# Two transformer layers on one core: all four heads' scores ahead of all four causal masks

## The edit

In layer 1 the scores of all four heads are issued first, with the waits for the earlier exponentials of both halves among them, and the four masks behind them. The signal for the first two heads comes with the second mask and that for the other two with the fourth. Layer 0 is as it was. No instruction of an engine is added or removed.

```diff
                                 head = slice(32 * hh, 32 * hh + 32)
                                 last = mm(ps[:, hh, q0:SEQ], k_st[head, own, g, kb * P:(kb + 1) * P],
                                           q_st[head, own, g, q0:SEQ], start=True, stop=not layer)
-                            if layer:
-                                for hh in (2 * half, 2 * half + 1):
-                                    last = mm(ps[:, hh, q0:q0 + P], future[:], identb[:], start=False, stop=True)
-                            last.then_inc(sems["scores_full"], 1)
+                            if not layer:
+                                last.then_inc(sems["scores_full"], 1)
+                        if layer:
+                            for hh in range(GH):
+                                last = mm(ps[:, hh, q0:q0 + P], future[:], identb[:], start=False, stop=True)
+                                if hh % 2:
+                                    last.then_inc(sems["scores_full"], 1)
```

## The program it belongs to

```python
scale = 1.0 / jnp.sqrt(jnp.asarray(head_dim, q.dtype))
scores = jnp.einsum('bqhd,bkhd->bhqk', q, kr) * scale
causal = jnp.tril(jnp.ones((seqlen, seqlen), dtype=bool))
scores = jnp.where(causal[None, None], scores, -jnp.inf)
probs = jax.nn.softmax(scores, axis=-1)
y = jnp.einsum('bhqk,bkhd->bqhd', probs, vr).reshape(bsz, seqlen, dim)
...
for e in range(N_EXPERTS):
    h = jax.nn.silu(xt @ ew1[e].T) * (xt @ ew3[e].T)
    y = y + ge[:, e:e + 1] * (h @ ew2[e].T)
```

## Baseline

| | |
|---|---|
| time, median of 3 runs | 1026.93 us (1019.56 to 1027.75) |
| profiled execution | 1024.52 us, its span 1022.5 us |
| PE busy | 909.9 us (89%) |
| DVE busy | 697.2 us (68%) |
| ACT busy | 571.7 us (56%) |
| POOL busy | 159.3 us (16%) |
| mean granted TensorE clock | 0.975 |
| layer 1 exponentials wait for the masks (L1074) | 99.5 us, 98 times |
| layer 1 rounds | from 516.6 to 961.8 us |

### One profiled run, no edit

One profiled execution on the slowest core, in us unless ns is written; L12 is line 12 of the kernel. 1 busy time (PEld: TensorE's weight loads), 2 busy tenths in 40 slices (PEclk: granted clock), 3 DMA queues, 4 the chain that ended last, 5 costly groups with the idle time before them and its releaser, 6 DMA issues. The chain is left out here.

```text
span 1022.5 us, 18144 instructions
## 1 busy us (share of the span) xinstructions
PE 909.9 (89%) x6651; PEld 437.6 (43%) x6651; DVE 697.2 (68%) x2088; ACT 571.7 (56%) x833; POOL 159.3 (16%) x132
## 2 busy tenths in 40 slices
PE   6687899899998998998989899899999899899965
PEld 2112234434344343443544535454544445355443
DVE  5765475666756766668567666777778786857576
ACT  2486866566666666667556364464646455555411
POOL 1100002113021030210201202111102020112110
PEclk9699999999999999999999979999999999999988
DMA  7120222211222112220230402204040404031200
GB/s 251 53 76 8 83 84 84 94 47 38 94 83 94 48 37 94 84 93 1 65 113 17 160 1 71 85 17 140 17 141 16 141 2 155 2 107 39 74 1 23
DMA packets 51735, 72.36 MB, mean 71 GB/s; under 512 B 3284, under 2 KB 49148, under 8 KB 49340
## 3 DMA queue, kind: packets, MB, share of 16 engines
q1 hardware_dynamic: 51356, 69.71, 20.9%
q10 hardware_dynamic: 288, 1.45, 0.4%
HBM read 53.90 MB, written 17.26 MB: 70 GB/s over the span
## 5 line engine op out<-in xcount | busy, mean ns | idle before, releaser
L482 ACT ACTIVATE prob<-ps 128x1024 f32<-128x1024 f32 (+3 forms) x512 | 423.8, 863 | 211.4 <-PE ps L1070 111.1
L1088 PE MATMUL ps<-prob,vals 128*32 128x512 f32 (+3 forms) x2048 | 236.9, 535 | 4.6 <-DVE o_sb L793 2.9
L1070 PE MATMUL ps<-q_st,k_st 32*128 32x512 f16 (+3 forms) x1024 | 145.6, 349 | 26.1 <-ACT prob L482 19.0
L893 DVE SCALAR_TENSOR_TENSOR work<-work,ps 128x512 f32<-128x512 f32 x136 | 93.3, 686 | 101.8 <-ACT work L537 101.1
L537 ACT ACTIVATE work<-ps 128x512 f32<-128x512 f32 x136 | 81.3, 598 | 135.5 <-PE ps L1211 133.5
L1232 PEld LDWEIGHTS ps<-down,work 128*128 128x128 f32 x1088 | 141.5, 194 | 19.1 <-issue 2.7
L1232 PE MATMUL ps<-down,work 128*128 128x128 f32 x1088 | 144.9, 279 | 0.9 <-POOL work L450 0.9
L1209 PE MATMUL ps<-f_hi,up_hi 128*128 128x512 f16 x272 | 106.0, 390 | 20.1 <-DVE x_mix L824 9.1
L450 POOL TENSOR_TENSOR work<-work 128x512 f32<-128x512 f32 x56 | 74.0, 1322 | 317.4 <-DVE work L899 299.1
L1070 PEld LDWEIGHTS ps<-q_st,k_st 32*128 32x128 f16 x1024 | 40.6, 91 | 180.7 <-ACT prob L482 103.6
L450 POOL TENSOR_TENSOR work<-work,gate_cols 128x512 f32<-128x512 f32 x50 | 65.4, 1308 | 271.8 <-DVE work L899 271.8
(11 more groups left out here) (179 smaller groups left out, 932.6 us busy)
## 6 DMA issues: line engine op xcount, KB each, us to landing
k_st<-k_rows SPq DMA_DIRECT2D x16, 512.0 KB, 4.0
q_st<-q_rows SPq DMA_DIRECT2D x16, 512.0 KB, 3.8
work<-g_rows SPq DMA_DIRECT2D x4, 2048.0 KB, 7.7
gate_cols<-g_rows SPq DMA_DIRECT2D x4, 2048.0 KB, 7.3
work<-g_rows SPq DMA_DIRECT2D x4, 1536.0 KB, 6.6
gate_cols<-g_rows SPq DMA_DIRECT2D x3, 1536.0 KB, 6.7
k_rows<-khi SPq DMA_DIRECT2D x32, 128.0 KB, 2.4
q_rows<-qhi SPq DMA_DIRECT2D x32, 128.0 KB, 3.4
```

The costliest lines, as they stand in the source:

```text
L482: A(prob[:, j % 3, 2 * half:2 * half + 2, q0:SEQ], ps[:, 2 * half:2 * half + 2, q0:SEQ], ACT.Exp, scale=SCORE_SCALE[layer]).then_inc(sems[ ...
L893: V.scalar_tensor_tensor(u[:, k % 2, :], th[:, k % 2, :], 1.0, ps[:, AB, :], ALU.add, ALU.mult).then_inc(a_read, 1)
L1070: last = mm(ps[:, hh, q0:SEQ], k_st[head, own, g, kb * P:(kb + 1) * P], q_st[head, own, g, q0:SEQ], start=True, stop=not layer)
L1088: last = mm(ps[32 * hh:32 * hh + 32, OB, q0:SEQ], vh, prob[:, j % 3, hh, q0:SEQ], start=kb == 0, stop=kb == NT - 1)
```

## A guess before measuring

The prediction took layer 1 to be bound by TensorE's in-order stream: 44 us freed less 18 us of losses gives 26 us net, so 1001 us, with 986 to 1014 us for 8 in 10.

## Measured

The edit hardly moved the run time (-0.48%).

| | before | changed |
|---|---|---|
| time, median of 20 runs | 1026.02 us (1016.42 to 1031.14) | 1018.87 us (1011.48 to 1022.73) |
| ratio | 1 | 0.9952, 95% interval 0.993 to 0.9973 |
| span of the profiled execution | 1022.5 us | 1017.8 us |
| PE busy | 909.9 us | 884.5 us |
| mean granted TensorE clock | 0.975 | 0.971 |

The kernel is faster by half a per cent, about 5 us by the ratio and 7 by the medians. The forecast was 25 us.

What follows compares the result with a forecast made beforehand.

Steps and rivals of the forecast that it cites:

- The saving in TensorE's hold: Layer 1's rounds: a 512-wide round holds TensorE 0.57 us instead of 0.98; over all four widths about 44 us less.
- the forecast's own sum: A round after the change: its four scores plus two mask pairs of 0.12 us; 0.10 us is lost at each turn back.
- The step that failed is the subtraction of losses: From the 44 us freed in layer 1, 18 us of waiting were taken off, leaving 26 us.
- the first three rounds of a sequence: They run ahead of waits for the tokens, their transpose and the normed sum, which the saving lengthens: about 9 us lost.
- late exponentials: At 22 waits of the scores, 0.55 us follows instead of 0.44 and ScalarE idles: some 6 us more lost.
- waits on VectorE: New TensorE waits in layer 1 on the nearer VectorE: perhaps 3 us lost.
- The busy share: Layer 1, 516 to 962 us: TensorE busy 415.3 of 446.0 us, VectorE 322.6, ScalarE 241.3, so TensorE's stream binds.
- the forecast's slow case: Nearly every round waits for earlier exponentials, bubbles eat all 44 us, clock stays 0.92: about 1038 us; slower by over 1%: 0.03.

## Afterwards

### Why the prediction was wrong

The main cause of the small gain is that the paths through VectorE and ScalarE were almost as long as TensorE's, although TensorE was busy 93% of layer 1's rounds, so that most of its freed time turned into waiting. The change frees some 43 us of it. A kernel that leaves out the masks and issues two products of their shape ahead of a round's scores has nearly the same TensorE work (some 47 us freed), and its heads' signals wait for no more than before: it gained only about 13 us (1008.5 against 1021.2 us). One without masks or such products, with some 75 us freed, gained 16. Some 2 to 5 us more went, as far as the runs tell, because the change puts all four masks behind the wait for the second exponential of the round before: with four such products ahead of the scores instead, which holds TensorE longer, the kernel took 0.9899 of the time before, the changed one 0.9952.

The traces of the kernel before and of the changed one show the hand-over. In each, the fourth sequence was followed back from the next one's first score to its own, at each step to what released the instruction or to the one ahead of it (releasers are inferred from semaphore events). Before, this chain of 52.5 us lies 37.6 us on TensorE, 10.2 on VectorE and 3.0 on ScalarE. After, of 51.7 us, it lies 27.3 on TensorE, 14.5 on VectorE and 4.5 on ScalarE, and 5.4 us are time for which the trace shows neither work nor a wait (1.7 before).

- **The saving in TensorE's hold was right.** It was forecast that a 512-wide round falls from 0.98 to 0.57 us and that 128 rounds save 44 us. In the changed trace four scores start at 752.21 and the masks at 752.54, and rounds in which nothing waits save 0.42, 0.37, 0.31 and 0.24 us by width, some 43 us in all. The saving of the 384-wide rounds was put at 0.39 us; by the forecast's own sum (0.27 for two scores, 0.10 for the turn) it is 0.37 at most, as measured.
- **The step that failed is the subtraction of losses.** It was said that the first three rounds of a sequence lose 9 us, late exponentials 6 and waits on VectorE 3, together 18 of 44. The loss is 36 to 38 of 43. The waits listed before the change were taken as a measure of how much slack there was. They only tell where TensorE already stood idle; a chain of another engine that ended just before TensorE came had no row at all. In the first round of a sequence the work behind the masks moved from 0.98 to 0.90 us after the start, then waited for VectorE's copy of o_sb. On the mean of four sequences, rounds 1-2, 4-6, 9-10 and 13-16 freed 3.95 us a sequence and took 0.94 us longer in sum; rounds 3, 7-8 and 11-12 freed 1.41 and brought 1.74.
- **The busy share misled.** From the first mask to the last the stretch got 8.8 us shorter, TensorE's busy time fell 25.9 us, and idle time took the other 17.1. In the regular sequences the time per sequence fell from 52.5 to 51.7 us with 5.4 us freed, and even with no masks at all it stayed at 51.0 to 51.3.
- **It isn't VectorE alone either.** With 25 us of its work taken out of the kernel before (its busy time fell from 697.2 to 671.8 us), the gain was 0.5% (0.995, 0.9911 to 0.9988), and the same in the changed kernel gave 0.9913 of before. The relief of TensorE brought a fifth to a third of its size where no masks stood behind the wait, that of VectorE about a fifth. This fits an end that passes from engine to engine; ScalarE was not tried.
- **The price of late exponentials was named and too small.** It was said that 0.55 us follow such a wait instead of 0.44 and that this costs 6 us more with the idle time of ScalarE. The waits of the scores for the exponentials rose from 22 (6.5 us) to 34 (16.1 us). Late waits were taken as fixed in number, but a faster TensorE comes early to more of them, and where a wait falls among the scores the exponentials can resume later: in one place at 747.75 instead of 747.45 us, and the round's whole saving was gone.
- **The signal's tie is not the cost; the work behind the wait is the likelier one.** In kernels that leave out the masks and issue products of their shape ahead of the wait, tying the signal cost 1 us or nothing with two of them (0.9872 against 0.9868 of before). With four, so that TensorE was held longer than in the changed kernel (0.64 against 0.56 us in a 512-wide round), the tied kernel still took 0.9899 (0.9858 to 0.994) of before, where the changed one took 0.9952 (0.993 to 0.9973). At the other end, the kernel before with both waits ahead of all scores, which frees nothing, took 1.0182 (1.0131 to 1.0232).
- **The clock is a small part of it.** The granted clock of the stretch was 0.98 before and 0.97 after, where the forecast's slow case had 0.92 throughout. In the kernels that freed TensorE without masks behind the wait it took more: the four executions without masks had a mean clock of 0.965, those of the kernel before beside them 0.976. At the same clock, 0.972, the one took 1003.0 and the other 1025.3 us; at 0.968 the kernel with two products ahead took 1009.8 and the kernel before 1028.4. So at equal clock some 22 of 75 us and 14 to 20 of 47 arrive, still well under half. That the freed time is itself what lowers the clock was not tried.

What stays open is how the 34 us lost whatever the order divide among the single joins. No run took the exponentials' own work away, so ScalarE's share in them was not tried. The kernels with two products ahead beat the changed one clear of the intervals (0.9829 to 0.9916 against 0.993 to 0.9973), but they also hold TensorE some 5 us less; with four ahead, which sets that right, the intervals overlap at their edges (0.9858 to 0.994), and the medians put the difference at 2 us, the ratios at 5.

The reordering's gain fits the Trainium skill, page TensorEngine Tiling (Array Packing), section Key Properties: changing the tiling mode drains TensorE, and different tiles work in parallel. The trace agrees: masks on all 128 rows held TensorE 0.22 us ahead of 32-row scores and 0.12 ahead of other 128-row work, and four 32-row scores took 0.33 us, two 0.32.

### What to carry to other kernels

When several in-order streams are woven by a fixed plan, neither the 93% busy share of an engine nor a short list of its waits says what its time is worth. Mark for each stretch which join follows the freed time and how early the other engine is there; time freed just ahead of a join that is already met closely is worth nothing. And when independent products are grouped to save turns, keep off the far side of a wait what needn't be there: what stands between the wait and the signal is paid by the engine that feeds the wait.

### What the runs showed of the hardware

Four 32-row products, 512 wide, cost hardly more than two (0.33 and 0.32 us), also with 128-row products behind them. But the overlap is lost when a wait falls among them: in the changed kernel the third score of a 384-wide round started at 755.19, 0.91 us after the first, and the masks 0.27 us behind it, as long as a pair takes alone. In 54 of the 128 rounds of that trace the second pair of scores started over 0.02 us after the first.
